# Two cross attention maxima moved to step 0, exponents spread over steps 7 to 12, and unread products ahead of TensorE's waits

### What does this kernel compute?

```python
# x, ctx: (8, 128, 256)
x = x + tanh(g_xattn[0]) * attention_over_features(layernorm(x), ctx, ctx, gamma)  # 8 heads, softmax over 256
x = x + tanh(g_ffn[0]) * gated_ffn(layernorm(x), gate_w, up_w, down_w, scales)     # 256 -> 768 -> 256
x = x + tanh(g_xattn[1]) * cross_attention(layernorm(x), ctx, Wq, bq, Wkv, bkv, Wp, bp)
    # q, k, v rounded to 127 steps; softmax over 1024 keys; probabilities rounded to 255 steps
x = x + tanh(g_ffn[1]) * mixture(layernorm(x), ...)   # 12 experts, 3 for each token
return x
```

### What does the change do?

Two maxima of layer 0's attention move to step 0, and the others one step forward in part; step 7 has none left. The turn of the maxima (`turn_max`) goes from step 8 to step 7 ahead of the turn of x, and ScalarE's reading of it from step 8 to step 6 of its own order. The exponents start at the end of step 7, and steps 9 and 10 have one instead of two. The order of units in the two PSUM banks changes with that, and so do the waits. `keep_awake` issues products into the half of the bank `obank` that nothing reads, with weights that are in place; they wait for nothing but their turn. `AWAKE` says how many of them stand ahead of the waits of a step (first table) and after its value products (second table).

```diff
-        EARLY = {1: ("ffn", 0), 2: ("ffn", 1), 3: ("ffn", 2),
-                 4: ("smax", 0), 5: ("smax", 2), 6: ("smax", 4), 7: ("smax", 6),
-                 9: ("sexp", 1), 10: ("sexp", 3), 11: ("sexp", 5), 12: ("sexp", 7)}
-        LATE = {4: ("smax", 1), 5: ("smax", 3), 6: ("smax", 5), 7: ("smax", 7),
-                8: ("sexp", 0), 9: ("sexp", 2), 10: ("sexp", 4), 11: ("sexp", 6)}
+        EARLY = {0: ("smax", 0), 1: ("ffn", 0), 2: ("ffn", 1), 3: ("ffn", 2),
+                 4: ("smax", 3), 5: ("smax", 5), 6: ("smax", 7),
+                 8: ("sexp", 1), 11: ("sexp", 5), 12: ("sexp", 7)}
+        LATE = {0: ("smax", 1), 3: ("smax", 2), 4: ("smax", 4), 5: ("smax", 6),
+                7: ("sexp", 0), 8: ("sexp", 2), 9: ("sexp", 3), 10: ("sexp", 4), 11: ("sexp", 6)}
+        AWAKE = {(True, True): ({0: 6, 5: 8, 7: 8}, {4: 3, 6: 6, 14: 10, 15: 10}),
+                 (False, True): ({0: 6, 5: 8}, {4: 6, 6: 10, 7: 6, 8: 10, 9: 4, 10: 4, 11: 6, 12: 6, 13: 10, 14: 10, 15: 10}),
+                 (False, False): ({}, {s: 8 for s in range(H) if s != 3})}
...
-            return xring[{"ffn": u, "smax": FU + u, "sexp": FU + NU + u, "z": FU + 2 * NU}[kind] % 2]
+            return xring[{"ffn": 2 + u, "smax": u if u < 2 else FU + u, "sexp": FU + NU + u, "z": FU + 2 * NU}[kind] % 2]
...
-                if u >= ring:
+                if banks is None and u == 1:
+                    pe.wait_ge(z_read, n)
+                elif banks is None and u in (2, 3):
+                    pe.wait_ge(ffn_read, FU * (n - 1) + u)
+                elif u >= ring:
                     pe.wait_ge(max_ready, NU * n + u + 1 - ring)
-                elif banks is None:
-                    pe.wait_ge(ffn_read, FU * n - 1 + u)
...
+                if has_a and u < 2:
+                    pe.wait_ge(max_ready, NU * (n + 1) + u + 1)
...
+                if s == 7 and has_a:
+                    pe.wait_ge(down_read, n + 1)
+                    turn_max(m)
                 if s == 7 and has_b:
-                    turn_x(n, 2, "q")
-                if s == 8 and has_a:
-                    pe.wait_ge(low_ready["q"], n + 1)
-                    turn_max(m)
-                if s == 9 and has_b:
                     if has_a:
                         pe.wait_ge(mT_ready, m + 1)
+                    turn_x(n, 2, "q")
+                if s == 9 and has_b:
                     queries(n)
...
+            def keep_awake(count):
+                for _ in range(count):
+                    mm(obank[:, D:2 * D], wah[:, 0, 0:P], wah[:, 0, 0:D], start=True, stop=True)
...
             def body(b, first, more, has_a, has_b):
+                before_m, after_v = AWAKE[(has_a, has_b)]
                 for s in range(H):
                     scores(b, s, first)
+                    keep_awake(before_m.get(s, 0))
                     m_use(b, s, first, has_a, has_b)
...
                         values_c(b - 1, H + s - 4, False)
-                    extra(b, *unit(LATE, s, has_a, has_b))
+                    keep_awake(after_v.get(s, 0))
+                    extra(b, *unit(LATE, s, has_a, has_b), has_a)
...
+                    if s == 6 and has_a:
+                        negate_max(m)
                     if s == 7 and has_b:
                         high(n, "q", xqh)
-                    if s == 8 and has_a:
-                        negate_max(m)
...
+                    if s == 0 and has_b:
+                        low(n, "ffn", xl, xh)
                     extra(b, *unit(EARLY, s, has_a, has_b))
...
-                    if s == 0 and has_b:
-                        low(n, "ffn", xl, xh)
```

More of the change, by code:

```diff
@@ L777, in turn_x, with ffn_up @@
                 turn(xn[k], turned[kind])
-            def ffn_up(n, u, bank=None):
+            def ffn_up(n, u, bank=None, has_a=False):
                 if u == 0:
@@ L911, in m_use_late @@
                     columns_a(m, 1)
+            def keep_awake(count):
+                for _ in range(count):
+                    mm(obank[:, D:2 * D], wah[:, 0, 0:P], wah[:, 0, 0:D], start=True, stop=True)
             def body(b, first, more, has_a, has_b):
+                before_m, after_v = AWAKE[(has_a, has_b)]
                 for s in range(H):
                     scores(b, s, first)
+                    keep_awake(before_m.get(s, 0))
                     m_use(b, s, first, has_a, has_b)
-                    extra(b, *unit(EARLY, s, has_a, has_b))
+                    extra(b, *unit(EARLY, s, has_a, has_b), has_a)
                     if s >= 4:
@@ L921, in body, with extra @@
                         values_c(b - 1, H + s - 4, False)
-                    extra(b, *unit(LATE, s, has_a, has_b))
+                    keep_awake(after_v.get(s, 0))
+                    extra(b, *unit(LATE, s, has_a, has_b), has_a)
                     m_use_late(b, s, first, has_a, has_b)
-            def extra(b, kind, k):
+            def extra(b, kind, k, has_a):
                 if kind == "smax":
@@ L930, in extra @@
                 if kind == "ffn":
-                    ffn_up(b + 1, k)
+                    ffn_up(b + 1, k, None, has_a)
             nc.tensor.transpose(mbank[:, 0:NV], rows[0:NV, :], identf[0:NV, 0:NV]).then_inc(vecs_turned, 1)
```

### Where does the old version spend its time?

How to read it: one execution, slowest core, us unless ns; L and a number is a source line. 1 busy time by engine, 2 the same in 40 slices (tenths; PEclk the granted TensorE clock), 3 DMA queues, 4 the chain that set the end, 5 groups by cost and what they waited for, 6 DMA issues and landing times.

```text
span 795.6 us, 14626 instructions
## 1 busy us (share of the span) xinstructions
PE 558.9 (70%) x5044; PEld 381.2 (48%) x5093; DVE 563.5 (71%) x1172; ACT 417.2 (52%) x758; POOL 269.3 (34%) x431
## 2 busy tenths in 40 slices
PE   0794586786786876865966875552179998989934
PEld 0453333444344434443543443331168887978824
DVE  4576726857878778678578577563859998988913
ACT  0253223566567566665665666661166675857600
POOL 4000403314224143143152112120236778787540
PEclk9996667788798888898988966555579999999975
DMA  6200000635435334344354355671457889898632
GB/s 221 93 2 0 1 1 27 120 71 90 80 74 102 64 71 98 66 86 79 73 91 82 67 101 99 120 127 33 148 172 193 256 213 265 220 250 243 139 49 96
DMA packets 176408, 87.18 MB, mean 110 GB/s; under 512 B 139082, under 2 KB 168225, under 8 KB 176353
## 3 DMA queue, kind: packets, MB, share of 16 engines
q1 hardware_dynamic: 167521, 74.41, 38.7%
q0 software_dynamic: 8832, 12.06, 8.4%
HBM read 43.46 MB, written 9.44 MB: 66 GB/s over the span
## 4 chain that ended last, share of the span: by engine, by line
DVE 27%; PE 24%; issue 13%; POOL 11%; ACT 10%; DMA 6%; DVEq 6%; SPq 1%; POOLq 1%; ACTq 0%
DVE nmx L1548 7%; ACT p16f L1243 5%; POOL ysum L673 5%; DVEq L1873 4%; DMA ysum<-stage,scratch 3%; PE slot L828 3%; DVE msb L1483 2%; PE slot L702 2%; POOL qm_flat L593 2%; PE mbank L702 2%; PE mbank L800 2%; PE tbank L759 2%; PE tbank L756 1%; DMA fa_flat<-xrows,scratch 1%; PE tbank L771 1%
## 5 line engine op out<-in xcount | busy, mean ns | idle before, releaser
L1243 ACT ACTIVATE p16f<-slot,nb,qsc 128x1024 f16<-128x1024 f32 x128 | 154.1, 1204 | 83.1 <-POOL nb L613 82.8
L1548 DVE TENSOR_REDUCE nmx<-slot 128x1 f32<-128x1024 f32 x128 | 155.5, 1219 | 57.8 <-PE slot L828 57.1
L828 PE MATMUL slot<-kT_flat,qT 128*128 128x512 bf16 x207 | 86.3, 487 | 53.3 <-ACT p16f L1243 47.8
L613 POOL TENSOR_SCALAR nb<-nmx,qsc 128x1 f32<-128x1 f32 x128 | 34.0, 266 | 248.8 <-DVE nmx L1548 236.4
L673 POOL DMA_INDIRECT ysum<-stage,scratch x46 | 80.9, 1759 | 43.2 <-DVE stage L1880 22.6
L581 POOL TENSOR_TENSOR rstd<-ve,neg_half 128x1 f32<-128x1 f32 x32 | 17.6, 549 | 149.9 <-DVE ve L1451 128.1
L839 PEld LDWEIGHTS obank<-vint,scratch 128*128 128x128 f16 x1024 | 45.9, 103 | 24.8 <-issue 9.2
L1374 ACT ACTIVATE ex_flat<-slot,scratch 128x256 f32<-128x256 f32 x115 | 55.2, 480 | 3.2 <-PE slot L702 3.2
L1352 ACT ACTIVATE stage<-obank 128x1024 f16<-128x1024 f16 x23 | 23.5, 1023 | 55.8 <-PE obank L1071 55.8
L1206 ACT ACTIVATE stage<-tbank 128x512 f32<-128x512 f32 x54 | 31.7, 598 | 37.4 <-PE tbank L759 37.2
L839 PE MATMUL obank<-vint,scratch 128*128 128x16 f16 x1024 | 47.3, 173 | 5.1 <-DMA scratch<-p16f 5.1
(11 more groups left out here) (353 smaller groups left out, 1485.5 us busy)
## 6 DMA issues: line engine op xcount, KB each, us to landing
scratch<-in_L_ffn_w_dram SPq DMA_DIRECT2D x46, 640.0 KB, 5.5
scratch<-p16f SPq DMA_TRANSPOSE x128, 3.1
cs_flat<-in_ctx_dram SPq DMA_DIRECT2D x1, 1024.0 KB, 5.5
xs<-in_x_dram SPq DMA_DIRECT2D x1, 1024.0 KB, 8.4
ysum<-scratch SPq DMA_DIRECT2D x1, 1024.0 KB, 4.6
xrows<-xr SPq DMA_DIRECT2D x8, 128.0 KB, 2.0
cs_flat<-ysum SPq DMA_DIRECT2D x2, 512.0 KB, 4.4
out_dram<-qm_flat SPq DMA_DIRECT2D x8, 128.0 KB, 1.8
```

The costliest lines, as they stand in the source:

```text
L613: nc.gpsimd.tensor_scalar(nb[:, s:s + 1], nmx[:, s:s + 1], qsc[:, s:s + 1], LN_P, ALU.mult, ALU.add).then_inc(bias_ready, 1)
L828: last = mm(slot[s % 2][:, t * 512:(t + 1) * 512], qT[:, s // 2, s % 2, :], kT[:, s // 2, t * 512:(t + 1) * 512], start=True, stop=True)
L1243: fn(p16[:, s % NP, :], slot[s % 2][:, :], ACT.Exp, scale=qsc[:, s:s + 1], bias=nb[:, s:s + 1], accum_out=sm[:, s:s + 1]).then_inc(exp_rea ...
L1548: nc.vector.tensor_reduce(nmx[:, s:s + 1], slot[s % 2][:, :], op=ALU.max, axis=AX.X, negate=True).then_inc(negmax_ready, 1)
```

### How long did it take before?

| what | number |
| --- | --- |
| measured time, median of 3 (lowest to highest) | 808.34 us (801.45 to 809.51) |
| the profiled execution's own time | 797.4 us |
| its span in the trace | 795.6 us |
| mean granted TensorE clock | 0.817 |
| busy share: PE, PEld, DVE, ACT, POOL | 70%, 48%, 71%, 52%, 34% |
| chain that ended last, by engine | DVE 27%, PE 24%, issue 13%, POOL 11%, ACT 10%, DMA 6% |
| blocks 4 and 5 together (DVE line 1575, 352.00 to 460.48 us) | 108.48 us |
| last block but one (460.48 to 502.39 us) | 41.91 us |
| last block (502.39 to 537.63 us) | 35.24 us |

### What was predicted before the run?

The prediction took a chain of waits between VectorE, ScalarE and TensorE, with TensorE at half clock behind waits, as the bound. About 14 us from six blocks and 6 us from the last two made about 20 us: 788 us, range 768 to 807.

### Faster or slower?

The kernel now needs 3.3% less time.

The changed kernel took 777.42 us (median of 4 executions, 775.77 to 782.69) beside 808.92 us for the kernel before (median of 4, 801.45 to 811.13). The ratio is 0.9669, with a 95% interval of 0.962 to 0.9718, so about 27 us came off by the ratio and 31.5 us by the medians. The profiled execution took 776.37 us with a span of 774.6 us, and its mean granted TensorE clock was 0.887 instead of 0.817.

The account below looks back on a forecast made before the run.

Parts of the forecast that it names:

- No single engine is the limit, and TensorE is late where it has just idled: In the six full blocks, about 54 us each, waits pass between VectorE, ScalarE and TensorE; behind a wait TensorE runs at half clock.
- Added products cost about 1 us of delay in a full block: In a full block, 51 added products are 5.6 us, mostly where TensorE waits; about 1 us counts as delay.
- The down product gives back 1.3 us: In the feed-forward of a full block, the down product of 2.74 us gets 1.3 us shorter if the clock holds.
- The start of the exponents gives back about 2 us: Where the exponents start in a full block, about 2 us come back if the added products hold the clock.
- The move of one exponent takes about 1 us off a block, and that of two maxima about as much: One exponent moved from the crowded 18.00 us stretch into step 7 saves about 1 us; two maxima in step 0 empty step 7 similarly.
- Half of 4 to 5 us a block, 14 us over six: Full blocks gain 4 to 5 us each at best; half expected, 2 to 2.5 us, about 14 us over six.
- two reasons: Why only half the gain in full blocks was expected: DVE and the transposing DMA become the next wait.
- 6 us in the last two blocks: Over 32 steps of the last two blocks, full clock saves 0.2 us a step, 6 us.
- the sum of about 20 us: Whole kernel: about 14 us from six full blocks and 6 us from the last two.
- The mixture of experts is untouched: The mixture of experts was to stay as it was, adding nothing to the gain.
- The other side: Clock stays down, fillers cost 0.21 us each: 10 us more in last blocks, 1 to 2 in others; slower by over 1%: 0.12.

### Why was the prediction right in direction and range, and too small in size?

The main cause: in a chain of waits through four engines TensorE idles for 1.4 to 2.3 us five times in a block (the fifth of the kernel before) and often works at 1.2 GHz behind such waits. The added products fill the waits and keep it mostly at 2.4 GHz. Alone, in the old order of units, they took the kernel from 809.35 to 789.62 us (ratio 0.9788); the new order alone gave 802.08 us (0.9943); both gave 777.42 us (0.9669). Whether the two together bring more than their separate gains (0.9943 times 0.9788 is 0.973), the intervals of these ratios do not decide. That the clock does it is shown by two blocks of the same work within one execution, with the same added products: 51.9 us at a granted clock of 1.00, 53.5 us at 0.94. They kept the same times to 0.01 us up to the point where the clock fell in one of them, and that one lost its 1.56 us in the next 8.5 us.

- No single engine is the limit, and TensorE is late where it has just idled: right. The down product of twelve parts went from 2.74 to 1.31 us, and the last block from a clock of 0.55 to 1.00. The Trainium skill, "TensorE: Matmul & The Clock Gate", Part 1, says that the default state is throttled and activity releases it. The traces agree: ahead of the turn of the maxima TensorE idled 2.77 us without the added products, and the products behind it started 0.21 us apart, later 0.11 us.
- Added products cost about 1 us of delay in a full block: borne out in the fifth block, the one that was followed. Of its 51 added products 25 stand in the chain with 3.70 us, but the fourteen ahead of the turn of the maxima were done 1.68 us before VectorE let the turn start, and only the eleven ahead of the down product outlasted its wait, by 0.8 us. It depends on the place: with the products of three steps moved behind their waits, the kernel took 802.05 us beside 804.92 (ratio 0.9967). Five of its six full blocks had a mean clock of 0.90 to 0.94, and still took 53.7 to 55.3 us: sixteen of the moved products delayed a block by 2.5 us, and the exponents began at the lower clock.
- The down product gives back 1.3 us: the product did (1.4 us), the stretch did not in the new order. From the start of the block to the end of the down product it took 15.9 us before and after, as three more instructions of VectorE (27 instead of 24) stand in it and the added products cost 0.8 us of it. In the old order, where they outlasted no wait there, that stretch went to 14.6 us.
- The start of the exponents gives back about 2 us: right against the new order without the added products (18.6 to 16.7 us in the stretch of the exponents, at the same work); against the kernel before it is 0.6 us, with 139 instead of 123 instructions of TensorE in the stretch.
- The move of one exponent takes about 1 us off a block, and that of two maxima about as much: this step failed as terms that stand by themselves. The order shortens the stretch from the down product to the first exponent by 2.2 us (9.6 to 7.4), but without the added products a wait of 2.77 us stands ahead of the turn of the maxima, and the stretches on either side, which also take over some of the work, lose 2.0 us (15.9 to 16.6 and 17.3 to 18.6) at clocks of 0.71 and 0.88. The fifth block of the new order alone took 54.6 us beside 54.7. With the added products in both, the new order took the second to sixth blocks from 264.3 to 257.7 us, 1.3 us a block instead of 2.
- Half of 4 to 5 us a block, 14 us over six: the profiles gave 16.2 us against the execution profiled first, and 18.7 and 21.3 us against two further profiles of the kernel before, so the discount by half was too large. Of its two reasons one is not borne out: TensorE waited for a transposing DMA once in the eight blocks, for 1.2 us (1.6 us before). The wait ahead of the turn does end with VectorE, 0.10 us after its last maximum.
- 6 us in the last two blocks: the term was too large, 4.8 us came off with the clock at 1.00 in both.
- The base of the subtraction: the sum of about 20 us was read from an execution of 797.4 us and taken from a median of 808.34 us. The difference of the two spans is 21.0 us, near the sum, partly by luck, as the terms above miss in both directions. So the miss of 10.6 us (788 predicted, 777.4 measured) is nearly all in the 10.9 us between that execution and that median. Usual executions of the kernel before lose more to the clock: two further profiles had spans 5.2 and 5.9 us longer, of which 2.5 and 5.0 us lay in the blocks, with full blocks of up to 56.9 us at 0.77. By the ratio the change is worth 27 us, by the medians 31.5 us. What executions near 809 us do was not seen in a trace, and stays open.
- The mixture of experts is untouched: right, 258.0 and 258.1 us behind the blocks.
- The other side, that the clock stays down and the added products only cost, for 825 us: did not happen. The clock was 0.90 to 1.00 in every block. Even with the products behind the waits the kernel was no slower than before.

### What carries over to other kernels?

Where a kernel is bound by a chain of waits and TensorE's clock is low in its stretches, price the products behind each wait at both clocks before moving any of them; an order that finishes work early may open a longer wait and pay for it in the next stretch. Work that nothing reads can be worth its time ahead of a wait that ends later than the work does, and the same work behind that wait is a plain delay. That such work stands in the chain does not yet make it a delay: compare its end with the end of the input that the wait is for. Before a sum is taken from a median, compare the profiled execution's own time with that median: if it is quicker, the trace understates what the usual execution loses.

### What was not expected of the hardware?

Blocks of identical work differ in one execution by what the clock happens to do: 53.65 us at 0.85 and 56.64 us at 0.77 next to each other in the kernel before, and an alternation of 51.9 us at 1.00 and 53.5 us at 0.94 with the added products in the old order. Executions of the kernel before spread over 798 to 811 us, those of the changed kernel over 775.8 to 782.7 us.

A shorter chain did not by itself raise the clock. With the new order alone the second to sixth blocks were granted 0.81 to 0.82, where the kernel before had 0.77 to 0.87 in three profiled executions, and the 2.2 us won in one stretch of a block were lost in its neighbours. Nor is a high mean clock enough: at 0.94 a block took 53.5 us with the added products ahead of the waits in the old order, and 54.0 to 54.2 us with part of them behind the waits in the new one.

Equal waits do not fix the clock either. With the added products in the old order, two blocks had VectorE's maxima at the same times to 0.01 us up to their 23rd microsecond and the same waits of TensorE just ahead (1.56 and 0.38 us); the clock then fell in one and stayed up in the other. And the half clock costs time only where TensorE is what the others wait for: an earlier 2 us at 0.50 in the first of these blocks moved none of VectorE's maxima, a later spell with TensorE busy nearly all the time cost 1.56 us.
